# A graph layer on one core: per-head products as 64-wide array tiles, loops written out, and a normalising write moved to GpSimd

## The diff under test

Four things are changed. (1) The products per head (keys, key-value sums, queries) use pairs of array tiles: the keys and queries with 64 rows x 128 columns (the two tiles of a pair write different banks), the key-value product with 64 columns each. That leaves out the blocks between different heads, which the kernel before multiplied by zero or masked. The order of heads in phi_k, phi_q and ksb becomes (even heads, odd heads), and it is put right again on the way out. (2) Both halves of the transposed x of pass 1 go through bank 0, since the keys take banks 1 to 4 and the sums banks 5 and 6. (3) GpSimd writes the normalised x of pass 1 as a tensor_scalar, in place of ScalarE's activation, right after it has made the reciprocal deviation of that tile. (4) All loops of both passes are written out. In pass 2 the low part of a is written in two instructions, and the queries of both halves are announced at the end together.

```diff
         def walk1(eng, step, edge):
-            for t in range(P1_FIRST):
+            for t in range(P1_BEFORE):
                 step(Tile(t))
-            with eng.Fori(0, P1_A) as i:
-                for u in range(RING):
-                    step(Tile(P1_FIRST + u, i))
...
+            for e in range(ET):
+                for u in range(RING):
+                    edge(Edges(e), u)
+                    step(Tile(P1_BEFORE + RING * e + u))
+                edge(Edges(e), RING)
         def walk2(eng, step):
-            for t in range(-2, P2_FIRST):
-                step(Tile(t))
-            with eng.Fori(0, P2_TURNS) as i:
-                for u in range(RING):
-                    step(Tile(P2_FIRST + u, i))
-            for t in range(P2_FIRST + RING * P2_TURNS, NT + 2):
+            for t in range(-2, NT + 2):
                 step(Tile(t))
...  GpSimd
+            def normal(t):
+                wait(pool, kv_done, count_of(t - RING, 1, 1))
+                m = mv[t.slot]
+                pool.tensor_scalar(xn1[t.slot][:, :, 1:P + 1], xin[t.slot][:, :].rearrange("p (c f) -> p c f", c=C),
+                                   m[:, 1:2], m[:, 0:1], ALU.mult, ALU.add).then_inc(xn1_ready, 1)
             def step(t):
                 if (t + 2).within(NT):
                     rstd1(t + 2)
+                    normal(t + 2)
...  ScalarE, pass 1
-            def normal(t):
-                act.wait_ge(rstd1_ready, count_of(t, 2, 2))
-                wait(act, kv_done, count_of(t - RING, 1, 1))
-                m = mv[t.slot]
-                act.activation(xn1[t.slot][:, :, 0:P], xin[t.slot][:, :].rearrange("p (c f) -> p c f", c=C),
-                               ACT.Identity, bias=m[:, 0:1], scale=m[:, 1:2]).then_inc(xn1_ready, 1)
-                    act.activation(x1T[:, h * CH:(h + 1) * CH, :].rearrange("p c n -> p (c n)"), bank(h),
-                                   ACT.Copy).then_inc(x1T_ready, 1)
+                act.activation(x1T[:, h * CH:(h + 1) * CH, :].rearrange("p c n -> p (c n)"), bank(0),
+                               ACT.Copy).then_inc(x1T_ready, 1)
             def step(t):
-                if (t + 1).within(NT):
-                    normal(t + 1)
...
-                    negative_exp(ex1[:, h * HALF:(h + 1) * HALF], bank(2 + h), k_neg, kexp_done, count_of(t, 2, h + 1))
+                    negative_exp(ex1[:, h * HALF:(h + 1) * HALF].rearrange("p (i n) -> p i n", i=2), kp(h), k_neg,
+                                 kexp_done, count_of(t, 2, h + 1))
...  TensorE, pass 1
             def turn(t):
                 pe.wait_ge(xn1_ready, count_of(t, 1, 1))
                 for h in range(2):
-                    wait(pe, x1T_ready, count_of(t - 1, 2, h + 1))
+                    wait(pe, x1T_ready, count_of(t, 2, h))
                     for c in range(CH):
-                        mm = pe.transpose(wide(h, P, c), xn1[t.slot][:, h * CH + c, 0:P], ident[:, :])
+                        mm = pe.transpose(wide(0, P, c), xn1[t.slot][:, h * CH + c, 1:P + 1], ident[:, :])
...
-                    mm = pe.matmul(bank(4 + c // 3)[:, (c % 3) * (P + 1):(c % 3 + 1) * (P + 1)],
-                                   phi1[t.slot][0:rows, c * P:(c + 1) * P], xn1[t.slot][0:rows, c, :],
-                                   start=False, stop=False, skip_group_check=True)
+                    for i in range(2):
+                        mm = pe.matmul(kvp(c)[i * DH:(i + 1) * DH, :],
+                                       head_of(phi1[t.slot], c, i)[0:rows, :],
+                                       xn1[t.slot][0:rows, c, i * (DH + 1):(i + 1) * (DH + 1)],
+                                       start=False, stop=False, skip_group_check=True)
...
-                        mm = pe.matmul(wide(2 + h, P, c), x1T[:, h * CH + c, :], wkbd[:, h * CH + c, :],
-                                       start=True, stop=True)
+                        for i in range(2):
+                            rows = slice(i * DH, (i + 1) * DH)
+                            mm = pe.matmul(kp(h)[:, i, c * DH:(c + 1) * DH], x1T[rows, h * CH + c, :],
+                                           wkbd[rows, h * CH + c, rows], start=True, stop=True)
...  TensorE, pass 2
-                    for h in range(2):
-                        wait(pe, elu_ready, count_of(t, 2, h + 1))
-                        for c in range(CH):
-                            cc = h * CH + c
-                            mm = thrice(wide(2 + h, P, c), xT[:, cc, :], xT[:, C + cc, :], wq_hi[:, cc, :],
-                                        wq_lo[:, cc, :], True, True)
-                        mm.then_inc(q_done, 1)
+                    wait(pe, elu_ready, count_of(t, 2, 2))
+                    for c in range(C):
+                        for k in range(3):
+                            for i in range(2):
+                                rows = slice(i * DH, (i + 1) * DH)
+                                x_, w_ = xT[rows, c + (C if k == 2 else 0), :], (wq_lo if k == 1 else wq_hi)
+                                mm = pe.matmul(wide(2 + i, DH, c), x_, w_[rows, c, rows],
+                                               start=(k == 0), stop=(k == 2))
+                                if k == 2 and c == C - 1:
+                                    mm.then_inc(q_done, 1)
...  middle stage, VectorE
-            for c in range(C):
-                do(dve.scalar_tensor_tensor(kvn[:, c, :], bank(4 + c // 3)[:, (c % 3) * (P + 1):(c % 3) * (P + 1) + P],
-                                            rk[:, c:c + 1], bdmask[:, :], ALU.mult, ALU.mult))
+            for i in range(2):
+                rows = slice(i * DH, (i + 1) * DH)
+                for b in range(2):
+                    cs = slice(b * CH, (b + 1) * CH)
+                    do(dve.tensor_tensor(kvn[rows, cs, rows], kvs[b][rows, :, 1 - i:1 - i + DH],
+                                         rk[rows, cs, None].to_broadcast([DH, CH, DH]), ALU.mult))
```

More of the change, by code:

```diff
@@ L98, in gps_layer @@
     P1_A = (NT - P1_FIRST - RING * ET - 4) // RING
-    assert P1_A >= 1 and ET % 2 == 0 and ET >= 6
-    P2_FIRST = 3
-    P2_TURNS = (NTF - 2 - P2_FIRST) // RING
+    assert P1_A >= 1
     agg = nc.dram_tensor("agg_rows", (G_ROWS, D), F32, kind="Internal").ap()
@@ L144, in gps_layer @@
         m_lo = mreg[:, C * D // 2:].bitcast(F16).rearrange("p (c n) -> p c n", c=C)
-        XNW = C * (P + 1)
+        XNW = C * (P + 2)
         phi1 = [mreg[:, s * D:(s + 1) * D] for s in range(RING)]
@@ L259, in bank, with kp, kvp @@
             return ps[:, b, :]
+        def kp(h):
+            return ps[:, 1 + 2 * h:3 + 2 * h, 0:HALF // 2]
+        def kvp(c):
+            return ps[:, 5 + c // CH, (c % CH) * (DH + 1):(c % CH + 1) * (DH + 1)]
         idx_loaded = sem("idx_loaded")
@@ L348, in walk1 @@
         def walk1(eng, step, edge):
-            for t in range(P1_FIRST):
+            for t in range(P1_BEFORE):
                 step(Tile(t))
-            with eng.Fori(0, P1_A) as i:
+            for e in range(ET):
                 for u in range(RING):
-                    step(Tile(P1_FIRST + u, i))
-            first = P1_FIRST + RING * P1_A
-            def period(e, tile):
-                for u in range(RING):
[L361 to L375, removed]
+                    edge(Edges(e), u)
+                    step(Tile(P1_BEFORE + RING * e + u))
+                edge(Edges(e), RING)
+            for t in range(P1_LAST, NT):
                 step(Tile(t))
         def walk2(eng, step):
-            for t in range(-2, P2_FIRST):
-                step(Tile(t))
-            with eng.Fori(0, P2_TURNS) as i:
-                for u in range(RING):
-                    step(Tile(P2_FIRST + u, i))
-            for t in range(P2_FIRST + RING * P2_TURNS, NT + 2):
+            for t in range(-2, NT + 2):
                 step(Tile(t))
@@ L398, in gps_layer @@
         PREP_ALL = PREP_OHN + 4
-        MID_KVN, MID_MAX, MID_ROW, MID_SCALE, MID_ALL = C + 13, C + 23, C + 30, C + 31, C + 39
+        MID_KVN, MID_MAX, MID_ROW, MID_SCALE, MID_ALL = C + 11, C + 21, C + 28, C + 29, C + 37
         GATE_EXP, GATE_N = 9, 27
@@ L492, in step @@
                     wait(sp, mix_done, count_of(o, 2, 2))
-                    sp.wait_ge(a_lo, count_of(n, 1, 1))
+                    sp.wait_ge(a_lo, count_of(n, 2, 2))
                     turn(aT[n.slot], as_, aT_loaded[n.slot])
@@ L544, in rstd1 @@
                 pool.tensor_copy(mvt[:, bass.ds(t.n, 1), :], m[:, None, :]).then_inc(mv_kept, 1)
+            def normal(t):
[3 more added lines that the diff above has]
+                                   m[:, 1:2], m[:, 0:1], ALU.mult, ALU.add).then_inc(xn1_ready, 1)
             rstd1(Tile(0))
+            pool.wait_ge(prep_dve, PREP_ALL)
+            normal(Tile(0))
             rstd1(Tile(1))
+            normal(Tile(1))
             pool.wait_ge(job_done, len(JOBS))
@@ L651, in negative_exp, with turn @@
                 act.activation(o, o, ACT.Exp, scale=-1.0).then_inc(done, 1)
```

(79 more changed lines are left out.)

## The program it belongs to

```python
edge_index = jnp.stack([src, dst])          # 2500 edges, 10000 nodes, 1024 features, float32
xn = _layernorm(x)
x = x + gnn(xn, edge_index, W, b) + mix(xn[None], Wq, Wk, Wv, Wo)[0]
x = x + ffn(_layernorm(x)[None], ...)[0]
# gnn: h = xn @ W.T + b; degree-normalised sum of h[col] into row, self loops included
# mix, 16 heads of 64 (linear attention over all nodes):
q, k, v = [einsum('bhsd,hde->bhse', heads(xn), w) for w in (Wq, Wk, Wv)]
phi_q, phi_k = elu(q) + 1, elu(k) + 1
kv = einsum('bhsd,bhse->bhde', phi_k, v);  k_sum = phi_k.sum(axis=2)
ctx = einsum('bhsd,bhde->bhse', phi_q, kv) / (einsum('bhsd,bhd->bhs', phi_q, k_sum) + EPS)
return combine(ctx) @ Wo
# ffn: a shared SwiGLU of width 32 plus the 2 best of 8 experts of a gated group
```

## Baseline

| what | before |
|---|---|
| median of 3 runs | 2777.83 us (2777.13 to 2778.43) |
| the profiled execution | 2776.52 us, span 2774.8 us, granted clock 0.985 |
| TensorE matmul busy (weight loads) | 2648.6 us, 95% (1643.6 us, 59%) |
| VectorE busy | 2272.6 us, 82% |
| ScalarE busy | 1273.3 us, 46% |
| GpSimd busy | 382.7 us, 14% |
| chain that ended last | PE 82%, DVE 8%, issue 3%, DMA 3%, ACT 2% |
| instruction queues (two) | 26 and 27 packets, 0.43 and 0.22 MB |

### Its profile

One profiled execution on the slowest core, in us unless ns is written; L12 is line 12 of the kernel. 1 busy time (PEld: TensorE's weight loads), 2 busy tenths in 40 slices (PEclk: granted clock), 3 DMA queues, 4 the chain that ended last, 5 costly groups with the idle time before them and its releaser, 6 DMA issues.

```text
span 2774.8 us, 49611 instructions
## 1 busy us (share of the span) xinstructions
PE 2648.6 (95%) x16454; PEld 1643.6 (59%) x16454; DVE 2272.6 (82%) x5164; ACT 1273.3 (46%) x1821; POOL 382.7 (14%) x595
## 2 busy tenths in 40 slices
PE   5899999869999999999999999999999999999997
PEld 4788888735555555555555555555555555555554
DVE  6678888768888888888888888888888888888884
ACT  1688888644344343434344343434343443434341
POOL 2134333101010101101010101101010101011010
PEclk9899999889999999999999999999999999999998
DMA  9985556445656555565656565555656555555641
GB/s 294 362 290 153 153 157 158 139 92 121 152 122 146 127 142 132 132 143 121 151 117 147 125 146 128 139 136 128 145 120 151 121 145 128 143 131 134 143 95 47
DMA packets 736557, 406.15 MB, mean 146 GB/s; under 512 B 678702, under 2 KB 678702, under 8 KB 736376
## 3 DMA queue, kind: packets, MB, share of 16 engines
q1 hardware_dynamic: 720072, 342.59, 51.0%
q10 hardware_dynamic: 10672, 41.94, 3.8%
q0 software_dynamic: 5760, 20.97, 3.3%
HBM read 146.38 MB, written 93.39 MB: 86 GB/s over the span
## 4 chain that ended last, share of the span: by engine, by line
PE 82%; DVE 8%; issue 3%; DMA 3%; ACT 2%; POOL 1%; DVEq 0%; ACTq 0%; SPq 0%; POOLq 0%
PE ps L955 19%; PE ps L957 19%; PE ps L958 19%; PE ps L964 5%; PE ps L965 5%; PE ps L966 5%; DMA agg_rows<-xn,e_idx 2%; PE ps L876 2%; DVE stats L1119 1%; PE ps L1007 1%; PE ps L892 1%; PE ps L991 1%; ACT mreg L649 1%; DVE mreg L1179 1%; PE ps L993 1%
## 5 line engine op out<-in xcount | busy, mean ns | idle before, releaser
L955 PE MATMUL ps<-w_hi,zreg 128*128 128x512 f16 x1264 | 480.7, 380 | 0.0
L957 PE MATMUL ps<-w_lo,zreg 128*128 128x512 f16 x1264 | 479.5, 379 | 0.0
L958 PE MATMUL ps<-w_hi,zreg 128*128 128x512 f16 x1264 | 479.3, 379 | 0.0
L957 PE MATMUL ps<-mreg,zreg 128*128 128x512 f16 x1264 | 479.1, 379 | 0.0
L958 PE MATMUL ps<-mreg,zreg 128*128 128x512 f16 x1264 | 479.1, 379 | 0.0
L955 PE MATMUL ps<-mreg,zreg 128*128 128x512 f16 x1264 | 479.0, 379 | 0.0
L760 ACT ACTIVATE greg<-greg,sc 128x1024 f16<-128x1024 f32 x79 | 90.7, 1148 | 429.6 <-DVE greg L1407 429.6
L602 POOL TENSOR_TENSOR phi<-phi,z 128x1024 f32<-128x1024 f32 x79 | 151.2, 1915 | 858.9 <-DVE z L1396 858.9
L731 ACT ACTIVATE xn<-zreg,mv 128x1024 f32<-128x1024 f32 x79 | 98.0, 1241 | 363.9 <-POOL mv L598 363.9
L767 ACT ACTIVATE exb<-exb 128x73 f32<-128x73 f32 x79 | 21.0, 265 | 467.4 <-DVE exb L1324 467.4
L955 PEld LDWEIGHTS ps<-w_hi,zreg 128*128 128x128 f16 x1264 | 123.8, 98 | 151.4 <-issue 20.9
(11 more groups left out here) (269 smaller groups left out, 5805.8 us busy)
## 6 DMA issues: line engine op xcount, KB each, us to landing
xreg<-in_x_dram SPq DMA_DIRECT2D x156, 512.0 KB, 3.6
greg<-agg_rows SPq DMA_DIRECT2D x78, 512.0 KB, 4.3
out_dram<-zreg SPq DMA_DIRECT2D x78, 512.0 KB, 3.3
agg_rows<-zreg ACTq DMA_DIRECT2D x10, 2048.0 KB, 14.7
agg_rows<-zreg ACTq DMA_DIRECT2D x16, 1024.0 KB, 5.0
zreg<-in_L_gnn_W_dram SPq DMA_DIRECT2D x1, 4096.0 KB, 15.1
agg_rows<-zreg ACTq DMA_DIRECT2D x1, 4096.0 KB, 13.6
zreg<-in_L_mix_Wo_dram SPq DMA_DIRECT2D x2, 1536.0 KB, 9.4
```

The source lines that it names most:

```text
L955: pe.matmul(bank(4 + h), lhs[:, c, :], u_hi[:, c, cols], start=(quarter == 0 and c == 0), stop=False)
L957: pe.matmul(bank(4 + h), lhs[:, c, :], u_lo[:, c, cols], start=False, stop=False)
L958: mm = pe.matmul(bank(4 + h), lhs[:, C + c, :], u_hi[:, c, cols], start=False, stop=(quarter == 3 and c == C - 1))
```

## Timing with the edit

Run time went up by 3.2%.

| what | after |
|---|---|
| median of 4 runs | 2865.91 us (2864.79 to 2876.17); before beside it 2778.13 us |
| ratio | 1.0324, 95% interval 1.0299 to 1.0348 |
| the profiled execution | 2866.99 us, span 2864.9 us, granted clock 0.960 |
| TensorE matmul busy (weight loads) | 2646.3 us, 92% (1558.5 us) |
| VectorE, ScalarE, GpSimd busy | 2296.3, 1193.9, 470.7 us |

What follows compares the result with a forecast made beforehand. TensorE was taken to set pass 2 and never idle in pass 1 without edge groups, where a ring would now close. 2778 + 19 (ring) + 50 (scatter) - 2 (middle stage) = 2845 us, range 2750 to 2940; slower 0.75.

Steps and rivals of the forecast that it cites:

- The ring's size: Pass 1, one bank for transposed x: ScalarE steps, copy, transposes, key-value product and half the keys take 5.4 us a tile.
- the row pairs of the keys run side by side: Pass 1 keys: if the 64-wide pairs run side by side, the product falls from 1.95 us to about 1 us.
- The key-value product: Pass 1: as 64-wide pairs it falls from 1.95 us to about 1 us, counted as about 1.1 in the ring.
- Where the ring holds: Pass 1: the ring's 5.4 us, 1.0 above 4.4, counts over 19 tiles without edges, +19 us.
- The scatter term: Pass 1 with edges: GpSimd's write ahead of the scatter delays each of 20 scatters by 2.5 us, +50 us.
- Pass 2: Query products, 1.34 us a tile, become 0.67 to 1.34 plus mode changes, counted zero; the middle stage gains 2 us.
- two changes of array mode: Pass 2 query pairs: two mode changes of roughly 0.16 us a tile are added to the products' 0.67 to 1.34 us.
- Written-out loops: Both passes: writing out the loops removes nothing, since TensorE shows no gaps at their turns.

## Looking back

### Why the prediction was right

- **The outcome.** 2845 us was forecast, slower, and 2865.9 measured. The main cause: both halves of the transposed x of pass 1 pass through one PSUM bank, since the keys as row pairs take four banks, so ScalarE's copy, TensorE's transposes, the key-value product and the keys stand in one ring. With that one bank put into the kernel before and nothing else changed, it took 2922.0 us against 2777.4. With full-width keys the changed kernel took 2815.0 us, and with the second bank given back as well 2756.2: one bank and key pairs together cost it 110 us, 59 and 51.
- **The ring's size** was right: 5.4 us a tile forecast, for a copy, four transposes, the key-value product, half the keys and four ScalarE steps; 5.77 measured at full clock. The difference is the first half of the keys. The prediction let the row pairs of the keys run side by side in about 1 us; they took 2.00, as the full products did in 1.95. The key-value product came as forecast, 1.15 us.
- **Where the ring holds** was wrong. The prediction counted it in the 19 tiles without edge groups, 19 us, and took it to vanish in the other 60, whose 5.6 us were longer than its 5.4. TensorE waited for the copy in all 79 tiles, 116.5 us, and pass 1 grew by 114 us. The edge groups did not run beside the ring but lengthened it: with full-width keys, one bank and a granted clock of 1.00 a tile with edge groups took 6.4 us, and pass 1 grew by 67 us.
- **The scatter term**, 50 us for GpSimd's write standing ahead of each scatter, was not there in the changed kernel. Moving the write back to ScalarE left 2865.8 us. The write took 1.20 us, not the 1.9 of the nearest row, and in the ring's slack the scatter left the chain that ended last (DMA 3% before, 0% after). On the kernel before, the write together with written-out loops cost 8.8 us (2787.1 against 2778.3).
- **The clock** was missing from the sum. With the keys as row pairs the granted clock in pass 1 was 0.75, then 0.90; with full keys, in two banks, and all else equal it was 0.98 and 1.00, pass 1 was 47 us shorter and the kernel 51. Both kernels turn the ring in 5.8 us at full clock. Two kernels with key pairs show the low values (0.75 and 0.90, 0.76 and 0.92). Why they are granted less is open. Key pairs are not the only thing that goes with less: the kernel before with one bank was granted 0.93 to 0.96 in most of pass 1.
- **Pass 2** was set to zero and gained 27 us: from large product to large product the queries fell from 1.56 to 1.12 us in the tile looked at, 0.34 a tile on average. The prediction let two changes of array mode at 0.16 us each eat the gain; no row shows that price. The entry cost about 0.1 us, and the row pairs in float16 took 0.81 us where the full products took 1.34.
- **Written-out loops** "remove nothing", which was true of the kernel before (2107.1 us of pass 2 against 2107.8). It misses what they do once the query pairs are in: the kernel before with query pairs and its loops kept took 2901.0 us, 123 more, and VectorE stood still 23 times for 5.3 us, once a turn of the loop.

So 19 + 50 - 2 is near 88 by luck: the ring was right in kind and size and far too small in its count of tiles, and a scatter term that was not there stood in for the rest. The measured sum is: one bank 59, key pairs with their clock 51, the rest of pass 1 about 5, pass 2 minus 27. The bank and the key pairs belong together: with two banks for each half of the keys, two for the sums and one for the edges, eight banks leave one for the transposes. The Trainium skill names the price under TensorEngine Tiling (Array Packing), Gotcha 1: PSUM Pressure, different row tiles write to different banks; this kernel pays it with the copy's wait of 1.5 us a tile.

One gain did not reach the time. The key-value product as column pairs is 0.8 us shorter in each of 79 tiles, and with two banks and full keys pass 1 still took 428.5 us against 421.9 before: TensorE waited longer for VectorE's elu and the edge groups (59 us against 19). What sets the pace there was not tested.

### What to carry to other kernels

Before array tiles are taken for the columns they save, count the PSUM banks: a double buffer given up for them can close a ring through the evacuating engine that costs more than the columns. Draw that ring through every engine's program order and sum it for all tiles, also where another wait stands last today, and put into it whatever else the engines of the ring do in program order. Look at the weight loads beside the products: where loads fill the time, as in these float32 products, a row pair that still loads 128 columns a tile gains nothing, and a column pair that loads 64 does. And time a pair form by itself, in its own type and shape: row pairs in float16 gained here.

### What the hardware showed that was not expected

- Row pairs of 64 x 128 in float32: 32 records in 2.00 us, 16 full ones in 1.95, with weight loads 1.86 us of it in both; column pairs of 128 x 64, 32 records in 1.15 us with loads 1.02. Row pairs in float16: 48 products in 0.81 us from their first to the next large product, against 24 full ones in 1.34.
- With those float32 row pairs the granted clock fell to 0.75 and 0.90, where the same kernel with full-width keys held 0.98 and 1.00, though TensorE waited nearly as long in a turn of either at full clock (1.51 and 1.65 us). At the lower level the same 32 records took 3.68 us.
- A looped pass 2 with query pairs and one more VectorE instruction a tile lost 5.3 us of VectorE's time a turn and moved 115 more instruction packets; with the loops written out no such wait appeared.
